# K replication by DMA instead of VectorE copies, and all PV evictions on ScalarE, in an attention and coupling-FFN layer

## The diff under test

The two copies that fill `kr` for a step become two DMA transfers, issued by GpSimd (line 511 and 513 before). GpSimd waits for the projection of Q and K at the first step, for the pair of the step before to have landed, and for the products of step t-2; VectorE waits for the pair of its own step. In the value stage ScalarE evicts all three PSUM buffers, and VectorE keeps only the multiplication with V. The semaphore `s_pvd` and its bookkeeping go; three other waits, for the same buffers, now name `s_pev`. The arithmetic is the same.

```diff
@@ -500,20 +500,25 @@
                 gb = sacc_track[1]
                 kr_cov = prod_hist.get(t - 2, 0)
 
-                def dvK(v, t=t, krbuf=krbuf, qkv_tgt=qkv_tgt_qk,
-                        first=(t == 0), ga=ga, gb=gb, kr_cov=kr_cov):
+                def gpK(g, t=t, krbuf=krbuf, qkv_tgt=qkv_tgt_qk,
+                        first=(t == 0), kr_cov=kr_cov, kprev=s_krc.n):
                     if first:
-                        v.wait_ge(s_qkv.h, qkv_tgt)
+                        g.wait_ge(s_qkv.h, qkv_tgt)
+                    if kprev > 0:
+                        g.wait_ge(s_krc.h, kprev)
                     if kr_cov > 0:
-                        v.wait_ge(s_prod.h, kr_cov)
+                        g.wait_ge(s_prod.h, kr_cov)
                     src0 = (t % 2) * 64
                     ch = t // 2
-                    v.tensor_copy(kr[0:64, krbuf * 512: krbuf * 512 + 512],
-                                  ktsb[src0:src0 + 64, ch * 512: ch * 512 + 512])
-                    v.tensor_copy(kr[64:128, krbuf * 512: krbuf * 512 + 512],
-                                  ktsb[src0:src0 + 64, ch * 512: ch * 512 + 512]).then_inc(s_krc.h, 1)
-                    v.wait_ge(s_krc.h, KRC[0] + 1)
-                    KRC[0] += 1
+                    g.dma_start(kr[0:64, krbuf * 512: krbuf * 512 + 512],
+                                ktsb[src0:src0 + 64, ch * 512: ch * 512 + 512]).then_inc(s_krc.h, 16)
+                    g.dma_start(kr[64:128, krbuf * 512: krbuf * 512 + 512],
+                                ktsb[src0:src0 + 64, ch * 512: ch * 512 + 512]).then_inc(s_krc.h, 16)
+                P.gp.append(gpK)
+                krc_t = s_krc.inc(32)
+
+                def dvK(v, t=t, krbuf=krbuf, krc_t=krc_t, ga=ga, gb=gb):
+                    v.wait_ge(s_krc.h, krc_t)
                     krep = bass.AP(kr, krbuf * 512, [[1024, 128], [0, 4], [1, 512]])
                     if ga > 0:
                         v.wait_ge(s_sacc.h, ga)
...
@@ -638,8 +643,8 @@
                         te.wait_ge(s_ex4.h, e4t)
                     if qg > 0:
                         te.wait_ge(s_qkv.h, qg)
-                    if bank_gate is not None:
-                        te.wait_ge(bank_gate[0].h, bank_gate[1])
+                    if bank_gate > 0:
+                        te.wait_ge(s_pev.h, bank_gate)
                     for hh in range(2):
                         mm = te.matmul(pvb[:, hh * 512: hh * 512 + 512],
                                        exv[:, (hh * 8 + k) * 128: (hh * 8 + k) * 128 + 128],
@@ -651,31 +656,21 @@
 
                 ev_gate = sl_prd[slot]
 
-                if pb < 2:
-                    def acV(a, pvb=pvb, slot=slot, pexp_t=pexp_t, ev_gate=ev_gate):
-                        a.wait_ge(s_pexp.h, pexp_t)
-                        if ev_gate > 0:
-                            a.wait_ge(s_prd.h, ev_gate)
-                        a.activation(pexpsb[:, slot * 1024: slot * 1024 + 1024],
-                                     pvb, AF.Copy).then_inc(s_pev.h, 1)
-                    AVL.append((pi, acV))
-                    pvb_track[pb] = (s_pev, s_pev.inc())
-                else:
-                    def dvV(v, pvb=pvb, slot=slot, pexp_t=pexp_t, ev_gate=ev_gate):
-                        v.wait_ge(s_pexp.h, pexp_t)
-                        if ev_gate > 0:
-                            v.wait_ge(s_prd.h, ev_gate)
-                        v.tensor_copy(pexpsb[:, slot * 1024: slot * 1024 + 1024],
-                                      pvb).then_inc(s_pvd.h, 1)
-                    P.dve.append(dvV)
-                    pvb_track[pb] = (s_pvd, s_pvd.inc())
+                def acV(a, pvb=pvb, slot=slot, pexp_t=pexp_t, ev_gate=ev_gate):
+                    a.wait_ge(s_pexp.h, pexp_t)
+                    if ev_gate > 0:
+                        a.wait_ge(s_prd.h, ev_gate)
+                    a.activation(pexpsb[:, slot * 1024: slot * 1024 + 1024],
+                                 pvb, AF.Copy).then_inc(s_pev.h, 1)
+                AVL.append((pi, acV))
+                pvb_track[pb] = s_pev.inc()
 
                 prd_gate = sl_pacc[slot]
                 pev_t = pvb_track[pb]
 
                 def dvD(v, slot=slot, k=k, pev_t=pev_t, prd_gate=prd_gate,
                         vq=(qkv_tgt if pi == 0 else 0)):
-                    v.wait_ge(pev_t[0].h, pev_t[1])
+                    v.wait_ge(s_pev.h, pev_t)
                     if vq > 0:
                         v.wait_ge(s_qkv.h, vq)
                     if prd_gate > 0:
```

More of the change, by code:

```diff
@@ L211, in build_nc @@
                  "s_aoev s_fc s_sum s_st s_rstd s_x1 s_gcs s_gc s_shad s_l s_h "
-                 "s_tw s_x2 s_od s_odB s_x0tB s_x0fB s_dmp s_wq s_wf2 s_wgw s_wk s_wv s_shB s_krc s_ex4 s_pvd").split():
+                 "s_tw s_x2 s_od s_odB s_x0tB s_x0fB s_dmp s_wq s_wf2 s_wgw s_wk s_wv s_shB s_krc s_ex4").split():
         sems[name] = Sem(nc, es, name)
@@ L217, in build_nc @@
      s_tw, s_x2, s_od, s_odB, s_x0tB, s_x0fB, s_dmp, s_wq, s_wf2, s_wgw,
-     s_wk, s_wv, s_shB, s_krc, s_ex4, s_pvd) = (sems[n] for n in (
+     s_wk, s_wv, s_shB, s_krc, s_ex4) = (sems[n] for n in (
          "s_winit s_const s_x0tok s_x0T s_x0f s_peq s_qkv s_prod s_sacc s_exp2 "
@@ L221, in build_nc @@
          "s_sum s_st s_rstd s_x1 s_gcs s_gc s_shad s_l s_h s_tw s_x2 s_od "
-         "s_odB s_x0tB s_x0fB s_dmp s_wq s_wf2 s_wgw s_wk s_wv s_shB s_krc s_ex4 s_pvd").split())
+         "s_odB s_x0tB s_x0fB s_dmp s_wq s_wf2 s_wgw s_wk s_wv s_shB s_krc s_ex4").split())
     x0tok_sems = [s_x0tok, s_x0tB]
@@ L387, in build_nc @@
         sacc_track = {0: 0, 1: 0}
-        pvb_track = {0: None, 1: None, 2: None}
+        pvb_track = {0: 0, 1: 0, 2: 0}
         sl_prd = {0: 0, 1: 0}
@@ L451, in pe @@
                             te.wait_ge(s_x0T.h, x0T_tgt)
-                            if pv2g is not None:
-                                te.wait_ge(pv2g[0].h, pv2g[1])
+                            if pv2g > 0:
+                                te.wait_ge(s_pev.h, pv2g)
                         if firstm and sb_ == 0:
@@ L598, in peX @@
                 te.wait_ge(s_rcp2.h, rcp_t)
-                if pxg is not None:
-                    te.wait_ge(pxg[0].h, pxg[1])
+                if pxg > 0:
+                    te.wait_ge(s_pev.h, pxg)
                 te.matmul(pBIG[:, 1024:1536], e8[:, :], rcpf1[:, :], start=True, stop=True)
```

## The program it belongs to

```python
b, s, dm = x.shape
h, hd = (16, dm // 16)
Q = (x @ Wq.T).reshape(b, s, h, hd)
K = (x @ Wk.T).reshape(b, s, h, hd)
V = (x @ Wv.T).reshape(b, s, h, hd)
scores = jnp.einsum('bshd,bstd->bsht', Q, K) / math.sqrt(hd)
attn = jax.nn.softmax(scores, axis=-1)
out = jnp.einsum('bsht,bstd->bshd', attn, V).reshape(b, s, dm)
x = _layernorm(x + out @ Wfc.T)
...
for _ in range(3):
    tf = _coupling_net(out, cn_w1, cn_b1, ..., cn_w4, cn_b4)
    combined = 0.7 * gf + 0.3 * tf
    coupling = 0.1 + adaptive_range * (combined - 0.5) * 2.0
    out = out + coupling * _twist(out)
x = _layernorm(x + out)
```

## The kernel as it stood

| | before |
|---|---|
| time, median of 3 runs | 3462.84 us (3462.35 to 3526.95) |
| the profiled execution's time | 3462.53 us |
| its span, slowest core (all cores) | 3461.0 us (3442.1 to 3461.0) |
| TensorE matmul busy | 2152.0 us, 62% |
| VectorE busy | 1514.1 us, 44% |
| ScalarE busy | 1004.2 us, 29% |
| GpSimd busy | 40.7 us, 1% |
| mean granted TensorE clock, all cores | 0.787 to 0.789 |

### Its profile

The page is one execution under the profiler, slowest core; times in us unless marked ns, Lnnn a source line. Parts: engine busy times, 40 slices in busy tenths (PEclk is TensorE's granted clock), DMA queues, the critical chain, the costliest instruction groups (busy, mean ns, idle before and its releaser), DMA issues.

```text
span 3461.0 us, 35407 instructions; the slowest of 8 cores (3442.1 to 3461.0 us)
## 1 busy us (share of the span) xinstructions
PE 2152.0 (62%) x10736; PEld 1042.2 (30%) x10736; DVE 1514.1 (44%) x2165; ACT 1004.2 (29%) x1672; POOL 40.7 (1%) x71
## 2 busy tenths in 40 slices
PE   0467777686653657585706686776766527585765
PEld 0222313132111445364502122131311105453544
DVE  1065564637642233333312646656465423333343
ACT  0114142332300334343401241414232004343333
POOL 1000000000000000000000000000000000000000
PEclk9968788796886778787857786878878868787877
DMA  8310100001012000100071101000200120100000
GB/s 121 57 35 1 22 1 1 0 13 25 7 55 47 6 25 13 37 6 32 1 125 33 28 1 22 1 1 1 37 1 19 55 40 1 37 5 33 10 28 25
DMA packets 111650, 87.01 MB, mean 25 GB/s; under 512 B 84592, under 2 KB 89200, under 8 KB 111472
## 3 DMA queue, kind: packets, MB, share of 16 engines
q0 software_dynamic: 20336, 34.36, 6.6%
q1 hardware_dynamic: 91136, 50.40, 5.0%
HBM read 85.47 MB, written 16.78 MB: 30 GB/s over the span
## 4 chain that ended last, share of the span: by engine, by line
PE 20%; DVE 11%; issue 6%; ACT 5%; SPq 4%; DMA 2%; DVEq 2%; ACTq 0%; POOLq 0%
PE pBIG L1174 6%; PE pQK L459 5%; DVE pexpsb L668 3%; ACT pexpsb L659 3%; SPq L945 3%; DVE prodb L526 2%; PE pQK L1207 2%; PE pBIG L808 2%; DVE prdsb L683 2%; DMA x0tok<-x 1%; SPq L425 1%; DMA outTbf<-xstg 1%; PE pBIG L546 1%; DVE prodb L520 1%; DMA x0T<-x0tok 1%
## 5 line engine op out<-in xcount | busy, mean ns | idle before, releaser
L1174 PE MATMUL pBIG<-outTbf,cw1sb 128*128 128x256 bf16 x3072 | 457.6, 321 | 41.5 <-ACT h1T L1187 41.3
L683 DVE TENSOR_TENSOR prdsb<-pexpsb,vtsb 128x1024 bf16<-128x1024 bf16 x512 | 342.7, 691 | 246.6 <-ACT pexpsb L659 208.8
L659 ACT ACTIVATE pexpsb<-pBIG 128x1024 bf16<-128x1024 f32 x344 | 349.2, 1023 | 309.4 <-DVE prdsb L683 249.5
L1174 PEld LDWEIGHTS pBIG<-outTbf,cw1sb 128*128 128x128 bf16 x3072 | 336.8, 115 | 169.7 <-issue 64.3
L1313 DVE TENSOR_TENSOR Ptw<-outT,C4N 128x512 f32<-128x512 f32 x192 | 119.9, 687 | 494.2 <-ACT C4N L1300 492.1
L546 PE MATMUL pBIG<-prodb,indt 128*32 128x512 bf16 x1024 | 229.5, 547 | 150.4 <-DVE prodb L520 126.2
L644 PE MATMUL pBIG<-pfm,expf 128*128 128x512 bf16 x688 | 234.8, 429 | 73.5 <-ACT pexpsb L659 58.7
L459 PE MATMUL pQK<-x0T,wqsb 128*128 128x512 bf16 x512 | 127.9, 416 | 236.4 <-DMA x0T<-x0tok 236.0
L1187 ACT ACTIVATE h1T<-pBIG,cb1sb 128x256 bf16<-128x256 f32 x384 | 181.2, 473 | 246.5 <-PE pBIG L1174 246.1
L511 DVE COPY kr<-ktsb 64x512 bf16<-64x512 bf16 x128 | 36.5, 285 | 447.5 <-ACT ktsb L472 445.6
L668 DVE CAST pexpsb<-pQK 128x1024 bf16<-128x1024 f32 x168 | 204.6, 1218 | 0.0
(11 more groups left out here) (177 smaller groups left out, 1955.1 us busy)
## 6 DMA issues: line engine op xcount, KB each, us to landing
x0f<-x SPq DMA_DIRECT2D x32, 512.0 KB, 3.3
out<-x2slab SPq DMA_DIRECT2D x32, 512.0 KB, 2.6
x0tok<-x POOLq DMA_DIRECT2D x32, 256.0 KB, 3.6
x0T<-x0tok SPq DMA_TRANSPOSE x256, 2.3
wqsb<-wqT POOLq DMA_DIRECT2D x2, 2048.0 KB, 17.6
wksb<-wkT POOLq DMA_DIRECT2D x2, 2048.0 KB, 29.6
wvsb<-wvT POOLq DMA_DIRECT2D x2, 2048.0 KB, 41.6
wfcsb<-wfcT POOLq DMA_DIRECT2D x2, 2048.0 KB, 18.8
```

The source lines that it names most:

```text
L659: a.activation(pexpsb[:, slot * 1024: slot * 1024 + 1024], pvb, AF.Copy).then_inc(s_pev.h, 1)
L683: v.tensor_tensor(bass.AP(prdsb, slot * 1024, [[2048, 128], [512, 2], [1, 512]]), bass.AP(pexpsb, slot * 1024, [[2048, 128], [512, 2], [1, ...
L1174: mm = te.matmul(SLOT[bank][:, 0:256], cw1sb[:, (k * 8 + dch) * 128: (k * 8 + dch) * 128 + 128], outTbf[:, k * 512 + hf * 256: k * 512 + h ...
```

## A guess before measuring

It took VectorE to pace the score stage and VectorE and ScalarE waiting for each other to pace the value stage; 3463 - 96 + 90 = 3457 us, 8 times in 10 between 3370 and 3570.

## Timing with the edit

Faster: a run takes 3.4% less time than it did.

| | before | after |
|---|---|---|
| median of 10 runs each | 3464.01 us (3460.57 to 3555.91) | 3352.04 us (3343.38 to 3473.28) |
| ratio | | 0.9662, 95% interval 0.9646 to 0.9679 |
| span of the profiled execution, slowest core | 3461.0 us | 3343.8 us |

The kernel became faster by 3.4%. The ratio leaves out executions in which the cores of one die ran at a lower clock than the others; four of the ten runs after were such, which lifts that median by a few microseconds.

The account below looks back on a forecast made before the run.

Parts of the forecast that it names:

- 96 us won in the value stage: Value stage: ScalarE takes all 64 evictions, 77 us in place of 95; two thirds of 18 us counted, 12 a block.
- 90 us lost in the score stage: Score stage: K copies by GpSimd transfers make a step 3.8 us against 3.1, 0.7 us x 128 steps lost.
- a pair of K transfers takes 3.8 us against a step of 3.1: Score stage: estimated from a 3.6 us load of 256 KB, less for 64 KB, plus half a microsecond for the second issue.
- the wait for the landing of the pair before sets the step: Score stage: a pair starts only after the previous pair lands, so a step cannot be shorter than one pair, 3.8 us.
- near 3367: Score stage case: if a pair lands in 3.1 us, the value-stage gain stands alone, near 3367 us; no chance given.
- The direction and the mechanism: Value stage: VectorE and ScalarE wait for each other on two buffers, 1.48 us a step; moving casts to ScalarE gains.
- A third of the steps: Value stage: steps taken as unchanged because TensorE at its low clock paces them; two thirds of 18 us counted.
- 12 us were allowed for the output copies and their waits: Value stage: 12 us a block for eight output copies and waits, added to 65 us of evictions, making 77.
- 0.66 us of a step: Score stage: the K copies' share of a VectorE step, which leaves VectorE when they become transfers.
- The input loads behind the copies in GpSimd's queue: Next block's input loads queue behind the K copies; over 80 us of value stage covers them, so nothing counted.

## Afterwards

### Why the prediction was wrong

The prediction was 3457 us, no change, as the sum of 96 us won in the value stage and 90 us lost in the score stage, with a range of 3370 to 3570. The measured ratio of 0.9662 puts the kernel near 3347 us. The cause of the gain is the value stage: with ScalarE evicting all three PSUM buffers and the copies of K left on VectorE, the kernel took 3341.8 us against 3461.9, the whole gain.

- **The step that failed: a pair of K transfers takes 3.8 us against a step of 3.1, so 90 us are lost.** That the wait for the landing of the pair before sets the step was right: with one semaphore for each buffer of K in its place, a step took about 2.75 us instead of 3.02. The size was off. It was taken from the only row for GpSimd's queue, 3.6 us for a load of 256 KB, with a little taken off for 64 KB and half a microsecond added for the second issue. The 64 KB transfer landed in 1.9 us, so a pair took 2.4 us from first issue to last landing, and GpSimd issued again 0.6 us later, which the estimate did not have: 3.02 us in all. That is just under the 3.1 us of VectorE's copies and products. With the transfers alone put into the kernel before, it took 3459.7 us, ratio 0.9987 (0.9972 to 1.0003): not 90 us lost, but nothing. This term is most of the error of 110 us. The prediction did name the case, with "near 3367" for a pair of 3.1 us, but gave it too little weight; the 20 us from there to 3347 lie in the value stage.
- The Trainium skill, page "DMA: Bandwidth & Descriptors", section "Anatomy of one DMA — SWDGE (gpsimd) path", gives one transfer of this queue as about 2.0 us fixed plus its bytes over 436 GB/s; for 64 KB that is an estimate of 2.15 us. The trace is near it, with 1.9 us. For 256 KB the same sum of the Trainium skill is an estimate of 2.6 us, and there the trace differs, with 3.6 to 3.7 us; that load reads fp32 from off-chip memory and writes bf16.
- **The value stage: 12 us a block forecast, 15 measured** (119.5 us over eight blocks, from 760.4 to 640.9 us of value stage). The direction and the mechanism were right: two slots for the evicted probabilities, ScalarE and VectorE each waiting for the other. Two estimates inside were off, in opposite directions. A third of the steps was taken as held by TensorE at its low clock, 6 us a block. TensorE's mean clock in the middle of the stage was 0.81 before and 0.83 after, as low as assumed, but at a clock of 0.50 to 0.56 ScalarE was still busy 4.4 to 4.9 of 5 us, and nearly all steps outside the waits for the output copies took 1.0 us. Against that, 12 us were allowed for the output copies and their waits: 64 steps of 1.0 us and 80 us in all leave 16 us. That these two partly cancel is luck.
- **Why casting every third buffer on VectorE was so dear.** It was not only its 1.22 us. With two slots, ScalarE could not write the next one until VectorE had read it, and VectorE read it only after its cast. With a third slot and the casts left where they were, the cycle of three steps fell from 3.98 to 3.35 us and the kernel took 3398.6 us against 3461.9: over half of the value stage's gain without moving any work. The remainder is put down to the cast itself, since with three slots VectorE's own work of about 3.3 us nearly fills the cycle.
- **VectorE's share of a score step.** The copies were put at 0.66 us of a step; with the transfers alone VectorE's busy time fell by 70.6 us, 0.55 us a step. No part of the forecast hung on the difference.
- **The input loads behind the copies in GpSimd's queue cost nothing that the trace shows**, as forecast: the wait of TensorE for the transposed inputs stayed at 236 us, all of it at the start of the two batch items.

### What to carry to other kernels

When two engines share a job through two slots, price the cycle with its waits, not the busy times: an eviction given to the less busy engine can block the slot that the other one needs next. Moving a copy from an engine to a DMA queue gains only if the transfer, from issue to landing, is shorter than what it replaces or runs ahead of need; here 71 us of VectorE's busy time went and the time stayed. A landing time read from one transfer is a poor measure of another: 3.6 us for a load of 256 KB, 1.9 us for 64 KB. The two differ in size and in kind (a load from off-chip memory with a change of type, a copy within on-chip memory), and no run here tells the two apart. A wait for the transfer before serialises a queue: a semaphore for each buffer of K, with no wait for the pair before, took the changed kernel to 0.9584 of the kernel before, from 0.9662.

### What the runs showed of the hardware

- In the kernel after, a transfer of 64 KB between two places of the on-chip memory, issued by GpSimd, landed in 1.8 to 2.5 us (median 1.9); a load of 256 KB landed in 3.6 us before and 3.7 us after (medians). Each issue of 64 KB took GpSimd 0.52 us. Where they waited for it, VectorE started 0.16 us after a pair had landed and GpSimd issued again 0.6 us after it (medians).
- VectorE's bf16 products ran beside 220 of these 256 issues. The Trainium skill, page "SBUF — State Buffer", section "SBUF: two separate sides", says that GpSimd cannot write the descriptors of its transfers while VectorE runs an operation in a two-port mode. Neither the length of the issues (0.522 to 0.540 us) nor the landing times here show such a block; no row tells in which mode the products ran, so this is no test of that sentence.
- In the fourth block of each batch item one score step took 5.6 us instead of 3.0. The next pair was issued late (timeline of the kernel after):

```profile
750.50 0.52 POOL L515 DMA_DIRECT2D kr<-ktsb  x1
750.54 1.22 DVE L531 TENSOR_TENSOR prodb<-qtsb,kr 128x2048 bf16<-128x2048 bf16 x1
...
752.56 1.23 DVE L525 TENSOR_TENSOR prodb<-qtsb,kr 128x2048 bf16<-128x2048 bf16 x1 [0.80 <-PE pBIG L551]
753.71 1.22 DVE L531 TENSOR_TENSOR prodb<-qtsb,kr 128x2048 bf16<-128x2048 bf16 x1
...
755.67 0.52 POOL L513 DMA_DIRECT2D kr<-ktsb  x1 [4.65 <-DVE prodb L531]
```

GpSimd waits here for the products that began at 750.54 and ended at 751.8, and for the pair issued at 750.50, which landed at 752.4. GpSimd's own records show both waits over at 752.5, yet it issued at 755.67, 3.16 us after the second, where 0.6 us is usual. It is the same step, the tenth of the block, in both batch items and in all three kernels that move K by transfers, with 3.16 us each time. Products on VectorE stood beside it until 754.9, but the same products stood beside the issues that were on time. The cause was not tried and stays open. It costs about 2.6 us in two of eight blocks.
